# Scores of a head pair issued alternately on the two 64-row halves of TensorE

### What is the reference?

```python
x = layer_norm(x, ln_m_g, ln_m_b)            # context, (8, 120, 256)
lat = layer_norm(latents, ln_l_g, ln_l_b)    # x, layer-normed, (8, 256, 256)
q = lat @ Wq
kv = jnp.concatenate([x, lat], axis=1) @ Wkv
k, v = jnp.split(kv, 2, axis=-1)
q, k, v = (split_heads(q), split_heads(k), split_heads(v))   # 16 heads of 64
dots = jnp.einsum('bhid,bhjd->bhij', q, k) * scale
attn = jax.nn.softmax(dots, axis=-1)
out = jnp.einsum('bhij,bhjd->bhid', attn, v)
```

### What does the change do?

The scores of tiles 0 and 1, and of 2 and 3, are issued together, alternating between head 0's rows and head 1's rows, each head into a score bank of its own. A tile's number now means query chunk first: chunk j // 2, head j % 2. The wait on exponentials becomes one on all tiles before the two. Head 0's value product moves behind the transposes of tile 3, and waits for tiles 0 to 2.

```diff
@@ ScalarE, VectorE: copies and subtractions of transposed probabilities
-                        t, h = (s - 1) * TPP + j, j // 2
+                        t, c, h = (s - 1) * TPP + j, j // 2, j % 2
...
@@ scores(b, q, j)
-                h, c, par = j // 2, j % 2, q % 2
+                c, par = j // 2, q % 2
                 if j == 0:
                     pe.wait_ge(qk_ready, 2 * (s + 1))
-                wait(pe, exp_done, t - 1)
-                rows = slice(h * DH, (h + 1) * DH)
-                split_product(SCORE[j % 2][:, 0:NKV], lambda a: qT[rows, par, a, c * P:(c + 1) * P],
-                              lambda a: kT[rows, par, a, :], True, True).then_inc(scores_done, 1)
+                wait(pe, exp_done, t)
+                cols = slice(c * P, (c + 1) * P)
+                for n, (a, a2) in enumerate(((0, 0), (0, 1), (1, 0))):
+                    for h in range(2):
+                        rows = slice(h * DH, (h + 1) * DH)
+                        ins = T.matmul(SCORE[h][:, 0:NKV], qT[rows, par, a, cols], kT[rows, par, a2, :],
+                                       start=n == 0, stop=n == 2)
+                        if n == 2:
+                            ins.then_inc(scores_done, 1)
@@ v_times_probs(b, q, h)
-                pe.wait_ge(pT_ready, s * TPP + 2 * h + 2)
+                pe.wait_ge(pT_ready, s * TPP + TPP - 1 + h)
@@ step(b, q)
-                    if now:
+                    if now and j % 2 == 0:
                         scores(b, q, j)
...
+                    if prev and j == 3:
+                        v_times_probs(b, q - 1, 0)
                     for item in items[j]:
                         project(*item, (q + 1) % PAIRS, lefts.pop(0))
-                    late = q % PAIRS in (4, 5)
-                    if prev and j == (3 if late else 2):
-                        v_times_probs(b, q - 1, 0)
                     if prev and j == 3:
                         v_times_probs(b, q - 1, 1)
```

More of the change, by code:

```diff
@@ L666, in step @@
                     if stage_on(b, q, 1):
-                        t, h = (s - 1) * TPP + j, j // 2
+                        t, c, h = (s - 1) * TPP + j, j // 2, j % 2
                         act.wait_ge(trans_done, t + 1)
                         wait(act, av_done, 2 * (s - 2) + h + 1)
-                        nc.scalar.activation(probsT[:, h, 0, :, (j % 2) * P:(j % 2 + 1) * P],
+                        nc.scalar.activation(probsT[:, h, 0, :, c * P:(c + 1) * P],
                                              TRANS[j % 2][:, 0:KC * P].rearrange("p (c n) -> p c n", c=KC),
@@ L961, in step @@
                     if stage_on(b, q, 1):
-                        t, h = (s - 1) * TPP + j, j // 2
-                        cols = slice((j % 2) * P, (j % 2 + 1) * P)
+                        t, c, h = (s - 1) * TPP + j, j // 2, j % 2
+                        cols = slice(c * P, (c + 1) * P)
                         dve.wait_ge(pT_hi, t + 1)
```

### What does the profiler show before the change?

One profiled execution on the slowest core, in us unless ns is written; L12 is line 12 of the kernel. 1 busy time (PEld: TensorE's weight loads), 2 busy tenths in 40 slices (PEclk: granted clock), 3 DMA queues, 4 the chain that ended last, 5 costly groups with the idle time before them and its releaser, 6 DMA issues.

```text
span 1187.4 us, 24246 instructions
## 1 busy us (share of the span) xinstructions
PE 1088.1 (92%) x6624; PEld 918.8 (77%) x6625; DVE 660.0 (56%) x1618; ACT 567.6 (48%) x1346; POOL 489.4 (41%) x615
## 2 busy tenths in 40 slices
PE   3999999999999999999999996179999999999994
PEld 2787887887887888878878885068888888888884
DVE  5666666766666766766766666524333343343331
ACT  4566666666666667666666543022222222222221
POOL 5355564564564565564665437601111111111111
PEclk9999999999999999999999987579999999999998
DMA  5514344353353444434534634973765575363113
GB/s 179 150 55 143 128 155 159 110 190 124 135 183 106 155 163 140 152 132 159 170 124 130 198 109 151 299 243 83 218 185 171 152 231 166 98 200 70 27 23 84
DMA packets 82629, 173.70 MB, mean 146 GB/s; under 512 B 6984, under 2 KB 52104, under 8 KB 82568
## 3 DMA queue, kind: packets, MB, share of 16 engines
q1 hardware_dynamic: 68152, 157.51, 40.9%
q0 software_dynamic: 7296, 9.47, 4.6%
q10 hardware_dynamic: 7152, 6.35, 1.9%
HBM read 92.26 MB, written 83.15 MB: 148 GB/s over the span
## 4 chain that ended last, share of the span: by engine, by line
PE 84%; DMA 4%; ACT 4%; DVE 4%; issue 3%; ACTq 0%; POOLq 0%; DVEq 0%; SPq 0%; POOL 0%
PE bank L196 70%; PE bank L1205 9%; DMA W<-split_weights 4%; PE bank L1310 3%; DVE xin L842 1%; ACT probs L677 1%; ACT stage L653 1%; PE bank L1288 1%; ACT oT L690 1%; DMA stage<-in_L_xattn_Wkv 1%; ACT probsT L670 0%; PE bank L1153 0%; DMA split_weights<-stage 0%; DVE probsT L965 0%; ACT kT L629 0%
## 5 line engine op out<-in xcount | busy, mean ns | idle before, releaser
L546 POOL TENSOR_TENSOR probs<-probs,rinv 128x376 f32<-128x376 f32 x256 | 202.8, 813 | 266.9 <-DVE rinv L950 266.7
L196 PE MATMUL bank<-W,xgT 128*128 x960 | 236.1, 401 | 11.3 <-issue 9.0
L196 PEld LDWEIGHTS bank<-W,xgT 128*128 128x128 f32 x960 | 179.1, 190 | 53.7 <-issue 13.3
L602 POOL DMA_INDIRECT x_scratch<-y_sb,y_row x40 | 62.3, 1558 | 348.2 <-DVE y_sb L1104 348.2
L196 PE MATMUL bank<-kT,qT 64*128 64x376 f32 x768 | 201.6, 369 | 2.9 <-ACT probs L677 2.9
L677 ACT ACTIVATE probs<-bank,negmax 128x376 f32<-128x376 f32 x256 | 146.7, 573 | 50.6 <-DVE negmax L959 39.9
L196 PE MATMUL bank<-probsT,v_s 128*128 128x256 f32 (+1 forms) x1152 | 166.0, 293 | 4.2 <-DVE probsT L965 4.2
L670 ACT ACTIVATE probsT<-bank 128x384 fp32r<-128x384 f32 x256 | 125.1, 489 | 91.6 <-PE bank L1205 89.9
L965 DVE TENSOR_TENSOR probsT<-bank,probsT 128x384 fp32r<-128x384 f32 x256 | 142.1, 555 | 44.6 <-ACT probsT L670 35.6
L196 PEld LDWEIGHTS bank<-probsT,v_s 128*128 128x128 f32 (+1 forms) x1152 | 153.7, 197 | 9.0 <-DVE probsT L965 3.0
L196 PEld LDWEIGHTS bank<-kT,qT 64*128 64x128 f32 x768 | 120.5, 186 | 42.8 <-issue 17.0
(11 more groups left out here) (149 smaller groups left out, 1296.4 us busy)
## 6 DMA issues: line engine op xcount, KB each, us to landing
split_weights<-stage SPq DMA_DIRECT2D x48, 1024.0 KB, 4.9
W<-split_weights SPq DMA_DIRECT2D x96, 512.0 KB, 4.6
stage<-in_L_ffn_w SPq DMA_DIRECT2D x48, 512.0 KB, 5.9
slot_rows<-filler SPq DMA_DIRECT2D x8, 2193.0 KB, 10.4
xg<-slot_rows ACTq DMA_DIRECT2D x40, 129.0 KB, 4.1
xin<-in_x SPq DMA_DIRECT2D x8, 256.0 KB, 3.5
stage<-in_L_xattn_Wkv SPq DMA_DIRECT2D x2, 1024.0 KB, 8.9
x<-in_x SPq DMA_DIRECT2D x8, 256.0 KB, 2.8
```

The lines of the kernel that those rows point to most:

```text
L196: ins = nc.tensor.matmul(outp, stationary(a), moving(b), start=first and n == 0, stop=last and n == 2, **kw)
L546: nc.gpsimd.tensor_tensor(probs[:, j, 0:NKV], probs[:, j, 0:NKV], rinv[:, q % 2, j:j + 1].broadcast_to([P, NKV]), ALU.mult).then_inc(probs ...
L602: nc.gpsimd.indirect_dma_start(out=sum_dram, out_offset=bass.IndirectOffsetOnAxis(ap=y_row[:, par, :], axis=0), in_=y_sb[:, par, :], in_of ...
```

### How fast was the old version?

| | before |
|---|---|
| median of 3 runs | 1209.47 us (1198.55 to 3537.74) |
| span of the profiled execution | 1187.4 us |
| TensorE busy | 1088.1 us (92%) |
| VectorE busy | 660.0 us (56%) |
| ScalarE busy | 567.6 us (48%) |
| GpSimd busy | 489.4 us (41%) |
| granted TensorE clock, mean | 0.964 |

### Did it help?

New time over old: 1.0708, so slower.

| | before | after |
|---|---|---|
| median | 1206.08 us (4 runs) | 1283.50 us (4 runs, 1277.32 to 1288.74) |
| ratio to before | | 1.0708, 95% interval 1.0657 to 1.0759 |
| span of the profiled execution | 1187.4 us | 1280.1 us |
| TensorE busy, and its idle rest of the span | 1088.1 us, 99.3 us | 1044.9 us, 235.2 us |
| granted TensorE clock, mean | 0.964 | 0.932 |

The change made the kernel 7% slower. (One run of before, at 3537.74 us, is no measure of it and stays out of the ratio; the two medians alone give 1.064.) The profiled execution of the kernel before was faster than the four runs, so the spans lie 93 us apart and the medians 77. In the profile TensorE is busy 43 us less and idle 136 us more, which makes the 93 us.

The account below looks back on a forecast made before the run. TensorE was taken to bound the attention unless it has to wait; growth of 0.9 to 1.2 us a step, 60 to 75 us over 64 steps, from a start of 1200 gave 1270 us, range 1220 to 1315.

Parts of the forecast that it names:

- The two waits: Attention step: tiles 2 and 3 wait for both earlier exponentials; the first value product waits for tile 2's copy and subtraction.
- TensorE sets the time: Attention stage: TensorE is busy 195.5 of 200 us, so savings on scores come off the end unless it must wait.
- The scores save 1.2 to 1.6 us a step: Attention scores: with halves side by side, a pair of tiles takes 0.6 to 0.8 us instead of about 1.4.
- The third tile's scores would start 4.4 us into a step: First half of a step: VectorE and ScalarE work delays these scores from 3.78 to about 4.4 us, growing it 0.6 us.
- the named way to the other side: Attention: full overlap and earlier VectorE reductions halve the waits' cost; 1.5 us less scores outweighs them, near 1165 us; faster 0.12.
- the 0.6 us of growth: First half of a step: it grows by 0.6 us however fast the scores are, more with VectorE side work.
- The value product would wait 1.2 us: Second half: scores save 0.6 to 0.8 us, product waits 1.2; growth 0.3 to 0.6 us, 1.2 if halves don't overlap.
- 0.9 to 1.2 us in each of 64 steps, 60 to 75 us: Whole attention: both halves' growth together lengthens each step by 0.9 to 1.2 us, 60 to 75 us over 64 steps.
- halves that don't overlap: Attention scores: the case where the two 64-row halves do not run side by side, with a time near 1310 us.

### Why was the prediction right?

The forecast was 1270 us, slower by 5 to 6%; 1283.5 us was measured, 7% slower, within the range of 1220 to 1315. The two waits were foreseen, with about the right cost; the loss of clock behind them was not.

**The main cause** of the slower time: by issuing two tiles' scores together and putting the value product right behind the last transposes, the change makes TensorE wait twice in nearly every step, 67.7 us for exponentials and 53.7 us for a subtraction over the attention (4.8 us for both before), and the granted clock falls behind these waits, from 0.99 to 0.94 over the attention. This outweighs all that the scores saved. With the value product moved behind the projections that follow it the kernel took 1186.5 us, with the key projection moved into the other wait 1192.6 us, with both 1151.2 us: filled with work that has to be done anyway, the waits cost little, and the paired kernel then beats the kernel before (1195 to 1196 us in those runs).

**TensorE sets the time, so a saving there counts unless it has to wait.** Right. It was busy in 98% of a 200 us window before and in 80% after.

**The scores save 1.2 to 1.6 us a step if the halves run side by side.** They do, fully: six score matmuls took 0.72 us where three took 0.71, which is 1.4 us a step. The Trainium skill says the same under "TensorEngine Tiling (Array Packing)": tiles operate independently (Key Properties), with a speedup of up to 2 for a dimension of 64 or less (Theoretical Speedup); this case's trace agrees, with the full factor. Alternating between the two heads, as the change does, is not what it takes: three matmuls of one head and then three of the other took as long (1279.6 us).

**The third tile's scores would start 4.4 us into a step instead of 3.78, however fast the scores are.** Right in kind, slightly short in size (the terms given add up to 4.3): in a step without a v projection they start at 4.57 us. The chain that was named (output residues, maximum, subtraction, maximum, exponential) is the one in the trace, and its first maximum starts at 1.83 us as before: faster scores do not bring it forward, because VectorE is still on the output residues. This is also why the named way to the other side, near 1165 us, did not come about: it had VectorE get to the maxima earlier. (Its sum seems to halve the 0.6 us of growth as if it were the whole wait, though it was already net of the saved scores.)

**The value product would wait 1.2 us for its tile's copy and subtraction, and the second half of a step would grow by 0.3 to 0.6 us.** Right: TensorE is idle for 0.94 us there in such a step, and the half grew from 5.54 us (step from 334.73 to 344.06 us of the trace before) to 6.10 us (step from 366.47 to 377.14 us after).

**0.9 to 1.2 us in each of 64 steps, 60 to 75 us.** About right, at equal clock. A step without a v projection, as above, grew by 1.34 us; the eight kinds of step of a batch grew by 0.5 to 1.6 us (medians), read from the changed kernel with transposes that nothing uses keeping TensorE busy in both waits, and so at full clock. That kernel took 1245.6 us, 50 us more than the kernel before in those runs (1196.0), but the runs of before had a lower clock, 0.950 to 0.965 over the execution where the filled kernel had 0.970. At that clock the kernel before would take about 1182 us, estimated from its own runs, and the term is about 64 us, 1.0 us a step.

**The missing term was the clock.** The prediction put nothing for it and gave no reason. It costs 38 us, the 1283.5 us of the changed kernel against the 1245.6 us with that filling; by the estimate above the kernel before loses some 14 us in the same way (1196 against 1182), so that the change added about 24. That the result still lies within the range is in this respect luck: the upper end of the range allowed for halves that don't overlap (near 1310 us), which they do, and not for the clock. Windows of the changed kernel show how it goes:

```profile
302.00:303.80 1.80, 0.20 (x2) 0.00 (x0) 1.48 (x3) 1.57 (x6) 1.80 (x1) 1.00 0.00 0
303.80:313.40 9.60, 8.95 (x42) 7.87 (x42) 3.31 (x8) 3.42 (x9) 1.65 (x3) 0.64 0.52 164
```

In the first TensorE is busy 0.20 of 1.80 us at full clock. In the next 9.6 us the granted clock is 0.64 on average, which is a part at 2.4 GHz and a part at 1.2 GHz; a value product of nine matmuls takes 2.26 us there and 1.31 us in a step at full clock. These are the steps with the longest waits, the last of each batch: in all seven that the next batch follows, the second half takes 8.6 to 10.3 us, where the filled kernel has 7.2 to 7.9. That is 2.4 us a step on average, 16 of the 38 us. The Trainium skill describes such a swing under "TensorE: Matmul & The Clock Gate", HAM oscillation, for a loop that waits for DMA. Here waits of 1 to 2 us for VectorE and ScalarE bring it, and filling them takes it away; filling one of the two was enough (0.99 with the value product moved, 1.00 with the key projection moved).

### What carries over to other kernels?

When two issues of a pipeline are merged, count for each half what has to be finished before it and what independent work is left to put into the gap: a saving on the busiest engine counts only as far as its new waits are filled. Place independent products (projections for the next step) into those gaps rather than between things that don't wait. Short waits that recur on TensorE can have a second price, the clock of the work behind them: 38 us here, beside about 64 us for the waits themselves. Not all of them have it: with one of the two waits filled, 57 to 71 us of the other were left and the clock stayed at 0.99 to 1.00. So a forecast with new waits on TensorE needs a term for the clock, and a window's granted clock shows whether it came.

### What was not expected of the hardware?

- Matmuls on the two 64-row halves overlapped in both program orders that were run. Issued as three and three they run two at a time from the first 40 ns on, and a pair of tiles takes 0.72 us either way. The two that signal a finished tile, third and sixth in program order, are the last two to start (352.23 and 352.24 us in that trace, the other four by 352.07). The Trainium skill, "TensorE: Matmul & The Clock Gate", Part 3 (packing small matmuls), states that matmuls start and end strictly in program order; here the third starts behind matmuls that come after it, so the measurement decides.
- Useless work made the kernel faster: 896 added transposes of the identity, 38 us less (1283.5 to 1245.6 us).
- Taking away one wait of 53.7 us gave back 97 us, since the clock came back with it (0.94 over the attention of the changed kernel, 0.99 with the product moved), although the other wait stayed.
